# Attention with a feed-forward branch: v and k of the first pair in halves and tiles, projection of the second pair behind the first product with v

### What is the reference?

```python
xn = layernorm(x)                                   # x: [8, 512, 128]
# attention branch, on xn
zn = (xn - mean(xn)) / sqrt(var(xn) + 1e-5) * ln_w + ln_b
q, k, v = split_heads(zn @ W_qkv + b_qkv)           # 16 heads of 8 features
attn = softmax(einsum('bhqd,bhkd->bhqk', q, k) / sqrt(8))
a = xn + merge_heads(attn @ v) @ W_proj + b_proj
# feed-forward branch, on xn, with the row before it (x_prev)
xr, xk = mu_r * xn + (1 - mu_r) * x_prev, mu_k * xn + (1 - mu_k) * x_prev
f = sigmoid(xr @ W_r.T) * (relu(xk @ W_k.T) ** 2 @ W_v.T)
return x + a + f
```

### Which lines change?

v's product and its bias addition are done in two halves of two tiles each (banks 3 and 6) instead of in one piece; the first half comes ahead of the first full step's scores. k's tiles 2 and 3 get products of their own in bank J: tile 2 ahead of the second part of the first scores, tile 3 behind the first full step. Each has its own high part, low part and stack. `times_v(0)` stands behind step 1 and the second pair's projection ("qk") behind step 2; they change places. The high part of q's second half and the two tiles of k's first half are made on GpSimd, k's in two operations.

```diff
--- before.py
+++ after.py
@@ -54,7 +54,7 @@
 
 
 AFTER_STEP = {
-    0: ("v",), 1: ("qk",), 2: (0,), 3: (1,), 4: (2,), 5: (3,), 6: ("xn_t",), 7: (4,), 8: (5,), 9: (6,), 10: ("ffn_k",),
+    0: ("v",), 1: (0,), 2: ("qk",), 3: (1,), 4: (2,), 5: (3,), 6: ("xn_t",), 7: (4,), 8: (5,), 9: (6,), 10: ("ffn_k",),
     11: (7,), 12: ("ffn_r",), 13: (8,), 14: ("ffn_v",), 15: (9,), 16: (10,), 17: (11,), 18: (12,), 20: (13,), 21: (14, 15),
 }
 GATE_STEP = 12
@@ -145,8 +145,8 @@
         bank = ctx.enter_context(nc.psum_tensor("bank", [P, 8, T], F32))
         O, J = 2 * TRIO, 2 * TRIO + 1
         Q0 = (GH, GH + 1)
-        K_BANK = (J, TRIO)
-        V_BANK = O
+        K_BANK = J
+        V_BANK = (TRIO, O)
         Y_BANK = (GH, GH + 1)
         COUNT_BANK = 0
         XS, XJ, XO = 0, 4, 6
@@ -321,8 +321,11 @@
 
             pool.wait_ge(s_q_all0, 1)
             nc.gpsimd.tensor_scalar(q_hi[:, half(0)], q_all[:, half(0)], low, 0.0, ALU.mult, ALU.add).then_inc(s_q_hi, 1)
+            pool.wait_ge(s_q_all1, 1)
+            nc.gpsimd.tensor_scalar(q_hi[:, half(1)], q_all[:, half(1)], low, 0.0, ALU.mult, ALU.add).then_inc(s_q_hi1, 1)
             pool.wait_ge(s_k_all, 1)
-            nc.gpsimd.tensor_scalar(k_hi[:, half(0)], k_all[:, :], low, 0.0, ALU.mult, ALU.add).then_inc(s_k_hi0, 1)
+            for t in (1, 0):
+                nc.gpsimd.tensor_scalar(k_hi[:, tile(t)], k_all[:, tile(t)], low, 0.0, ALU.mult, ALU.add).then_inc(s_k_hi0, 1)
 
             pool.wait_ge(s_w, 16)
             nc.gpsimd.tensor_scalar(w_second[:, :], w_sb[:, W_SECOND, :], GROW, 0.0, ALU.mult, ALU.add)\
@@ -413,7 +416,6 @@
                     pe.wait_ge(s_q_all0, 1)
                     pe.wait_ge(s_k_own, 1)
                 else:
-                    pe.wait_ge(s_k_all, 1)
                     pe.wait_ge(s_q_all1, 1)
                 for j in range(GH):
                     own = slice(CW * j, CW * (j + 1))
@@ -422,17 +424,17 @@
                 mm.then_inc(s_scores, 1)
 
             def stacks_ready(g, kt):
-                if g == 0 and kt in (1, 2):
+                if g == 0 and kt > 0:
                     pe.wait_ge(s_q_st, 1)
                     pe.wait_ge(s_k_st, kt)
                 elif g > 0 and kt == 0:
                     pe.wait_ge(s_q_st, g + 1)
-                    pe.wait_ge(s_k_st, g + 2)
+                    pe.wait_ge(s_k_st, g + NT - 1)
 
             def scores(m):
                 pe.wait_ge(s_probs, m + 1)
                 if m == 1:
-                    pe.wait_ge(s_k_pair, 2)
+                    pe.wait_ge(s_v, 1)
                 first = step_bank(m)
                 if m == LAST:
                     for kt in range(NT):
@@ -456,7 +458,7 @@
                 g, kt = divmod(u, NT)
                 at, wide = (O, slice(0, T)) if g < NG - 1 else (J, slice(0, MOST))
                 if u == 0:
-                    pe.wait_ge(s_v, 1)
+                    pe.wait_ge(s_v, 2)
                 elif kt == 0 and at == O:
                     pe.wait_ge(s_o, g)
                 elif kt == 0:
@@ -484,11 +486,12 @@
 
             def job(name):
                 if name == "v":
-                    pe.wait_ge(s_w, 16)
                     pe.wait_ge(s_probs, 2)
-                    by_tokens(V_BANK, zn_T, w_v, range(NT), 0).then_inc(s_v_ps, 1)
+                    later_k(3)
+                    by_tokens(V_BANK[1], zn_T, w_v, range(HTILES, NT), 0).then_inc(s_v_ps, 1)
                 elif name == "qk":
                     pe.wait_ge(s_w_second, 1)
+                    pe.wait_ge(s_k_pair, NT)
                     pe.wait_ge(s_probs, 2)
                     nc.tensor.matmul(bank[:, J, :], w_second[:, :], zn_T[:, :], start=True, stop=True).then_inc(s_qk_ps, 1)
                 elif name == "xn_t":
@@ -530,8 +533,12 @@
                 pe.wait_ge(s_zn_T_odd, i + 1)
                 nc.tensor.matmul(bank[:, Q0[i], 0:HT], w_q_pair, zn_T[:, half(i)], start=True, stop=True).then_inc(s_q_ps, 1)
 
-            def first_k(i):
-                nc.tensor.matmul(bank[:, K_BANK[i], 0:HT], w_k_pair, zn_T[:, half(i)], start=True, stop=True)\
+            def first_k():
+                nc.tensor.matmul(bank[:, K_BANK, 0:HT], w_k_pair, zn_T[:, half(0)], start=True, stop=True)\
+                    .then_inc(s_k_ps, 1)
+
+            def later_k(t):
+                nc.tensor.matmul(bank[:, K_BANK, tile(t - HTILES)], w_k_pair, zn_T[:, tile(t)], start=True, stop=True)\
                     .then_inc(s_k_ps, 1)
 
             turn_zn(0)
@@ -541,12 +548,15 @@
             turn_zn(3)
             pe.wait_ge(s_w_pair, 16)
             first_q(0)
-            first_k(0)
+            first_k()
             first_q(1)
             first_scores(0)
+            pe.wait_ge(s_k_all, 1)
+            later_k(2)
             first_scores(1)
+            pe.wait_ge(s_w, 16)
             pe.wait_ge(s_probs, 1)
-            first_k(1)
+            by_tokens(V_BANK[0], zn_T, w_v, range(HTILES), 0).then_inc(s_v_ps, 1)
 
             for m in range(LAST + 1):
                 scores(m)
@@ -622,6 +632,24 @@
                 nc.vector.tensor_tensor(q_pair[:, half(i)], q_all[:, half(i)], q_hi[:, half(i)], ALU.subtract)\
                     .then_inc(s_q_pair, 1)
 
+            def k_low(t, whole):
+                nc.vector.tensor_tensor(k_pair[:, tile(t)], whole, k_hi[:, tile(t)], ALU.subtract).then_inc(s_k_pair, 1)
+
+            def k_high_low(t):
+                whole = bank[:, K_BANK, tile(t - HTILES)]
+                dve.wait_ge(s_k_ps, 3)
+                nc.vector.tensor_scalar(k_hi[:, tile(t)], whole, low, GROW, ALU.mult, ALU.mult).then_inc(s_k_hi1, 1)
+                dve.wait_ge(s_k_hi1, t - HTILES + 1)
+                nc.vector.scalar_tensor_tensor(k_pair[:, tile(t)], whole, GROW, k_hi[:, tile(t)], ALU.mult, ALU.subtract)\
+                    .then_inc(s_k_pair, 1)
+
+            def v_half(i):
+                dve.wait_ge(s_v_ps, i + 1)
+                nc.vector.tensor_tensor(v_sb[:, tiles_of(i), :, 0:DH],
+                                        bank[:, V_BANK[i], 0:HT].rearrange("p (t h d) -> p t h d", t=HTILES, h=H),
+                                        row_sb[:, 0:1, :].to_broadcast([P, HTILES, D])
+                                        .rearrange("p t (h d) -> p t h d", h=H), ALU.add).then_inc(s_v, 1)
+
             def stack(x, g, tokens, n):
 
                 pair, before, st, done = ((q_pair, s_q_pair, q_st, s_q_st), (k_pair, s_k_pair, k_st, s_k_st))[x]
@@ -693,34 +721,29 @@
             zn_turned(3)
 
             dve.wait_ge(s_k_ps, 1)
-            nc.vector.tensor_scalar(k_own[:, :], bank[:, K_BANK[0], 0:P], own_g0, GROW, ALU.mult, ALU.mult)\
+            nc.vector.tensor_scalar(k_own[:, :], bank[:, K_BANK, 0:P], own_g0, GROW, ALU.mult, ALU.mult)\
                 .then_inc(s_k_own, 1)
-            nc.vector.tensor_scalar(k_all[:, :], bank[:, K_BANK[0], 0:HT], GROW, None, ALU.mult).then_inc(s_k_all, 1)
+            nc.vector.tensor_scalar(k_all[:, :], bank[:, K_BANK, 0:HT], GROW, None, ALU.mult).then_inc(s_k_all, 1)
             q_low(0, s_q_hi)
-            dve.wait_ge(s_q_all1, 1)
-            nc.vector.tensor_scalar(q_hi[:, half(1)], q_all[:, half(1)], low, None, ALU.mult).then_inc(s_q_hi1, 1)
             q_low(1, s_q_hi1)
             dve.wait_ge(s_k_all, 1)
             dve.wait_ge(s_k_hi0, 1)
-            nc.vector.tensor_tensor(k_pair[:, half(0)], k_all[:, :], k_hi[:, half(0)], ALU.subtract).then_inc(s_k_pair, 1)
+            k_low(1, k_all[:, tile(1)])
             stack(0, 0, slice(0, T), 2)
             stack(1, 0, tile(1), 1)
-            dve.wait_ge(s_k_ps, 2)
-            nc.vector.tensor_scalar(k_hi[:, half(1)], bank[:, K_BANK[1], 0:HT], low, GROW, ALU.mult, ALU.mult)\
-                .then_inc(s_k_hi1, 1)
-            dve.wait_ge(s_k_hi1, 1)
-            nc.vector.scalar_tensor_tensor(k_pair[:, half(1)], bank[:, K_BANK[1], 0:HT], GROW, k_hi[:, half(1)], ALU.mult,
-                                           ALU.subtract).then_inc(s_k_pair, 1)
-            stack(1, 0, half(1), 2)
-
+            dve.wait_ge(s_k_hi0, 2)
+            k_low(0, k_all[:, tile(0)])
             dve.wait_ge(s_v_ones, 1)
             dve.wait_ge(s_rows, 16)
-            dve.wait_ge(s_v_ps, 1)
-            nc.vector.tensor_tensor(v_sb[:, :, :, 0:DH], bank[:, V_BANK, :].rearrange("p (t h d) -> p t h d", t=NT, h=H),
-                                    row_sb[:, 0:1, :].to_broadcast([P, NT, D]).rearrange("p t (h d) -> p t h d", h=H),
-                                    ALU.add).then_inc(s_v, 1)
+            v_half(0)
+            k_high_low(2)
+            stack(1, 0, tile(2), 3)
+            v_half(1)
+            k_high_low(3)
+            stack(1, 0, tile(3), NT)
+
             stack(0, 1, slice(0, T), 2)
-            stack(1, 1, slice(0, T), 2)
+            stack(1, 1, slice(0, T), NT)
 
             dve.wait_ge(s_qk_ps, 1)
             for g2 in range(PAIR_G):
```

### What did one profiled run look like?

One profiled execution on the slowest core, in us unless ns is written; L12 is line 12 of the kernel. 1 busy time (PEld: TensorE's weight loads), 2 busy tenths in 40 slices (PEclk: granted clock), 3 DMA queues, 4 the chain that ended last, 5 costly groups with the idle time before them and its releaser, 6 DMA issues.

```text
span 45.7 us, 889 instructions; the slowest of 8 cores (44.9 to 45.7 us)
## 1 busy us (share of the span) xinstructions
PE 39.9 (87%) x330; PEld 17.7 (39%) x330; DVE 27.1 (59%) x79; ACT 33.9 (74%) x33; POOL 17.4 (38%) x28
## 2 busy tenths in 40 slices
PE   3999089995999999999999999998999979889710
PEld 3998057532752111251223118265112224177400
DVE  0017976599879999269899749504700920099430
ACT  3810044669799999999999999999999898940400
POOL 3992740499998699600000069860000000000000
DMA  0392667200000000000000000000000000000032
GB/s 0 90 182 73 33 83 261 88 0 0 0 0 0 14 0 0 0 0 0 0 7 0 0 0 0 0 0 0 14 0 0 0 0 0 0 0 0 0 151 79
DMA packets 1011, 1.23 MB, mean 27 GB/s; under 512 B 112, under 2 KB 880, under 8 KB 1008
## 3 DMA queue, kind: packets, MB, share of 16 engines
q1 hardware_dynamic: 1008, 1.19, 12.1%
HBM read 0.93 MB, written 0.26 MB: 26 GB/s over the span
## 4 chain that ended last, share of the span: by engine, by line
ACT 48%; PE 28%; DMA 7%; issue 5%; DVE 4%; POOL 2%; SPq 1%; ACTq 0%; DVEq 0%
ACT probs L383 41%; PE bank L466 8%; DMA cols_z_sb<-cols_z 7%; PE bank L451 4%; ACT probs L392 3%; PE bank L481 3%; PE bank L534 2%; PE bank L531 2%; PE bank L475 2%; ACT probs L375 2%; PE bank L562 2%; POOL rstd L319 2%; PE bank L420 2%; ACT gate L387 2%; PE bank L526 1%
## 5 line engine op out<-in xcount | busy, mean ns | idle before, releaser
L383 ACT ACTIVATE probs<-bank 128x1536 f32<-128x1536 f32 (+3 forms) x21 | 25.9, 1360 | 0.5 <-PE bank L451 0.3
L466 PE MATMUL bank<-probs,v_sb 128*32 128x512 f32 (+1 forms) x128 | 16.0, 577 | 0.0
L451 PE MATMUL bank<-q_st,k_st 32*128 32x512 f16 (+1 forms) x60 | 7.9, 370 | 0.4 <-ACT probs L383 0.2
L451 PEld LDWEIGHTS bank<-q_st,k_st 32*128 32x128 f16 x60 | 2.1, 90 | 13.8 <-ACT probs L383 11.6
L651 DVE STREAM_TRANSPOSE o_T<-bank 128x512 f32<-128x512 f32 (+2 forms) x5 | 3.0, 601 | 7.4 <-PE bank L466 7.4
L516 PE MATMUL bank<-const-float32-0.0 128*128 128x128 f32 x22 | 4.3, 367 | 0.8 <-PEq L858 0.8
L516 PEld LDWEIGHTS bank<-const-float32-0.0 128*128 128x128 f32 x22 | 4.1, 282 | 0.7 <-issue 0.7
L347 POOL TENSOR_TENSOR k_act<-k_relu 128x512 f32<-128x512 f32 x1 | 1.0, 1041 | 7.7 <-DVE k_relu L747 7.7
L466 PEld LDWEIGHTS bank<-probs,v_sb 128*32 128x32 f32 x128 | 2.6, 108 | 3.4 <-issue 3.3
L365 ACT ACTIVATE zn_T<-bank,cols_z_sb 128x128 f32<-128x128 f32 x2 | 0.9, 458 | 3.0 <-PE bank L526 3.0
L336 POOL TENSOR_SCALAR xn<-cols_z_sb,mean_var,rstd 128x128 f32<-128x128 f32 x4 | 3.1, 786 | 0.0
(11 more groups left out here) (83 smaller groups left out, 55.0 us busy)
## 6 DMA issues: line engine op xcount, KB each, us to landing
w_sb<-w_rest SPq DMA_DIRECT2D x1, 384.0 KB, 4.3
out<-y_sb SPq DMA_DIRECT2D x1, 192.0 KB, 1.9
cols_z_sb<-cols_z SPq DMA_DIRECT2D x1, 136.0 KB, 2.5
cols_z_sb<-cols_z SPq DMA_DIRECT2D x1, 128.0 KB, 3.2
w_pair_sb<-w_first SPq DMA_DIRECT2D x1, 128.0 KB, 3.4
row_sb<-rows SPq DMA_DIRECT2D x1, 128.0 KB, 4.3
out<-y_sb SPq DMA_DIRECT2D x1, 64.0 KB, 1.7
```

Source lines behind the costliest of these rows:

```text
L383: nc.scalar.activation(probs[:, at:at + n, wide], bank[:, first:first + n, wide], ACT.Exp, scale=EXP_SCALE, bias=-SHIFT).then_inc(s_probs, 1)
L451: mm = nc.tensor.matmul(bank[:, first + i, wide], k_st[own, g, tile(kt)], q_st[own, g, wide], start=True, stop=True)
L466: mm = nc.tensor.matmul(bank[CW * j:CW * (j + 1), at, wide], v_sb[:, kt, GH * g + j, :], probs[:, slot(GH * u + j), wide], start=kt == 0, ...
```

### How fast was the old version?

| what | before |
|---|---|
| time, median of 3 runs | 47.68 us (47.44 to 48.09) |
| profiled execution: its own time, its span | 47.5 us, 45.7 us |
| PE (TensorE matmul) busy | 39.9 us, 87% |
| ACT (ScalarE) busy | 33.9 us, 74% |
| DVE (VectorE) busy | 27.1 us, 59% |
| POOL (GpSimd) busy | 17.4 us, 38% |
| exponentials of three banks (L383) | 21 in 25.9 us |
| granted TensorE clock, mean of each core | 0.995 to 1.000 |
| spans of the 8 cores | 44.9 to 45.7 us |

### Faster or slower?

Change in run time: +1.2%.

| what | before | after |
|---|---|---|
| time, median of 5 runs each | 47.68 us (47.44 to 48.09) | 48.33 us (47.70 to 49.51) |
| ratio, 95% interval | 1 | 1.0118 (1.0070 to 1.0167) |
| profiled execution: its own time, its span | 47.5 us, 45.7 us | 47.7 us, 45.9 us |
| shortest and longest span of the 8 cores | 44.9, 45.7 us | 45.6, 45.9 us |
| first exponential to last instruction, every core | 34.44 to 34.46 us | 35.08 to 35.10 us |

The change makes the kernel 1.2% slower. The last row but one is the sharpest measure here: cores start their first exponential at different times, but from there on all eight agree to 0.02 us. By it the change costs 0.64 us (35.09 - 34.45). It is called "the stretch" from here on.

What follows compares the result with a forecast made beforehand. ScalarE's back-to-back exponentials bound the stretch, with TensorE full behind; a 0.12 us earlier start is eaten by a 0.2 to 0.3 us gap, net +0.1 us on 47.68 us: 47.8 us, range 47.3 to 48.3.

Steps and rivals of the forecast that it cites:

- The start of the chain: Up to the first full step: half of v (0.58 us) replaces k's second half (0.70 us), starting it about 0.12 us earlier.
- The gap one step later: Before the second step's scores: tile 2's high part waits for tile 3's product, a gap of 0.2 to 0.3 us.
- Nothing gained or lost behind it: From the first product with v on: the same TensorE work in a busy stretch, so no term in the sum.
- the rows of the second pair: Late rows move by over a microsecond, but are wanted only some six microseconds later.
- The order of the jobs: Behind the first steps: the moved projection is the same TensorE work in a busy stretch, with no price of its own.

### Why the direction was right and the size was not

The forecast was 47.8 us, 0.1 us slower, in a range of 47.3 to 48.3; the median came to 48.33 us, 0.03 above the top. The ratio is 1.0118 (1.0070 to 1.0167), that is 0.56 us of 47.68 and so 48.24 us, just inside the range. In the stretch from the first exponential to the last instruction, the same on all cores, 34.45 us became 35.09.

**The main cause is one wait.** In the changed kernel k's tiles 2 and 3 get products of their own in one PSUM bank. So that VectorE doesn't read this bank while TensorE writes tile 3 there, the changed code lets it wait, before it reads tile 2, for the product of tile 3, which stands behind the first full step's scores. VectorE idles 0.41 us, then TensorE 0.36 us for the stack of tile 2, then ScalarE 0.48 us for the scores of the second step. With tile 2 in a bank of its own the stretch fell from 35.09 to 34.87 us, and with the first product with v waiting only for the exponentials that it reads to 34.66: 0.22 and then 0.21, together 0.43 of the 0.64 us, with all operations of the change in place. The second wait didn't bind in the changed kernel, where this product started 0.37 us behind the exponential in question (13.41 against 13.04 us); it binds once the first wait is gone. The exact wait alone was not run. With the product of tile 3 moved behind v's second half instead, VectorE's wait grew to 0.85 us and the stretch by 0.44 us. The Trainium skill, "PSUM — Partial Sum Buffer", section "PSUM bank collisions raise a hardware error", says that engines have to be kept apart by bank and quadrant and not by address. No run here shows a collision, or what a reader without the wait would find; the wait itself is in the code, and the edit of the bank took it out.

**The start of the chain: wrong in sign.** The forecast was that the first full step would start 0.12 us earlier, because half of v (0.58 us) is shorter than half of k (0.70 us), and that the stacks would be ready by then. It starts 0.16 us later against the first exponential. Half of v took 0.68 us, not half of the whole's 1.16, and started 0.14 us behind the exponential's end, where k's half had started 0.04 us behind it. And the stacks aren't ready: GpSimd makes the high parts of q's half and of k's two tiles in a row (0.49 us, then 0.99 us for two tiles where one operation on both took 0.71), VectorE waits 0.38 and 0.27 us for them, and the stack of k's tile 1 is ready at 1.82 us from the first exponential (11.01 - 9.19) instead of 1.65 (11.36 - 9.71). With the high part of q's second half back on VectorE and that of k's first half back in one GpSimd operation, the first step starts at 2.22 us, only 0.02 us earlier than before, and the stretch is 0.13 us shorter than with the change. So the two together are a loss, where the forecast took the first for neutral and gave the second no price; neither was undone alone.

**The gap one step later: right mechanism, too small.** The forecast named VectorE's wait for tile 3's product and put that product at 12.1 us, the second step's scores 0.1 to 0.2 us late. Counted from the first exponential that is 2.39 us (12.1 - 9.71); VectorE started at 2.82 (12.01 - 9.19). Of the 0.43 us between them 0.28 are the first step, forecast 0.12 us early and 0.16 late in fact; the rest, 0.15 us, fits the product itself, which took 0.49 us and not half of the 0.70 that the one of twice its width had taken. The three operations on half the width took 12.95 - 12.01 = 0.94 us, near the 0.9 foreseen. The second step's scores that need the stack came 0.69 us late (3.90 us from the first exponential instead of 3.21). So the term of the sum that failed is the gap, put at 0.2 to 0.3 us on a start 0.12 us early: ScalarE idled 0.48 us ahead of the second step, on a start 0.16 us late.

**Nothing gained or lost behind it: right.** The forecast had TensorE full from there on. It was busy for all 5.30 us of the stretch from 14.3 us in both kernels, and 0.67 us of delay at the scores of the fourth full step became 0.64 us at the end. VectorE started on the rows of the second pair 1.98 us later, counted from the first exponential (15.90 - 9.19 = 6.71 us instead of 14.44 - 9.71 = 4.73), and the end came no later for it, as forecast.

**The order of the jobs: put at nothing, not quite right.** The forecast gave the exchange of the first product with v and the second pair's projection no price. With tile 2's bank apart and the high parts back, the old order (which needed tile 3's product and v's second half in another bank) gave 0.07 us. The new order also brings the first product with v next to the first full step's exponential, for which it waited without need; without that wait the kernel with tile 2's bank apart was 0.21 us shorter.

What stays open: with the bank apart, the high parts back and the old order, the stretch is 34.61 us, 0.16 us above before. What is left of the change there is v in halves, one of them ahead, and k by tiles. The trace places the 0.16 us on VectorE, which must add the bias of v's half (0.42 us) before it comes to k's tile 2: the three operations on that tile take 0.93 us where those on k's half took 1.28, but they start 0.52 us later, and ScalarE idles 0.16 us for the second step's scores. No run moved v's half behind tile 2, and none joined the separate bank, the exact wait and the high parts back.

### What carries over to other kernels?

When a product is cut so that its first piece can be used early, look at where the second piece is written. Here both lay in one bank, the first piece's reader had to wait for both, and the cut bought nothing. Before an operation is moved to an engine with spare time, set its new finishing time against that of its consumer, as busy shares say nothing about it. And when an experiment gives back less than it should, look for the next wait on the same chain before giving up the theory: here a wait for more than the data needed hid half of the gain.

### What did the runs show of the hardware that was not expected?

- The time of small operations shrank less than their width. On GpSimd two tiles of 128x128 took 0.99 us in two operations and 0.71 us in one; on TensorE four products of half of v took 0.68 us where eight took 1.16; on VectorE the high part of k took 0.35 us on 128 columns and 0.48 on 256.
- With the same program, cores start the first exponential at 8.8 to 11.1 us, and then need the same time to 0.03 us, but for the latest of them, which needed 0.07 us less. In one profile (the kernel with tile 2 in a bank of its own and the exact wait) the three fp32 products of 128x256 for q and k ahead of the first exponential took 1.19, 1.06 and 0.94 us on core 5 and 0.83, 0.59 and 0.59 on core 3 of the same execution, both at a granted clock of 1.00; the runs don't show why.
